# Input in parts for the first norm, and two norm chunks moved into the stage before

## The chip, the cores and the metric

The kernel runs on one core of a Trainium2 chip. The metric is device time in microseconds (us) of one execution; the figure that counts is the median of several executions. A profiled execution also has a span: the time from its first to its last recorded instruction.

## What is computed

The input is a stream `x` of 8 sequences of 256 tokens with 128 features, which passes through twelve blocks, each added back to the stream. The change touches the joints around the first and the third block, which have the same weights, and the block between them:

```
def _layernorm(x, axis=-1, eps=1e-05):
    m = jnp.mean(x, axis=axis, keepdims=True)
    v = jnp.var(x, axis=axis, keepdims=True)
    return (x - m) / jnp.sqrt(v + eps)
...
x = L0_attn_x
x = x + 0.5 * _L0_ffn_ref(_layernorm(x, axis=-1), ...)   # windowed attention + gated MLP, two layers
x = x + _L0_attn_ref(_layernorm(x, axis=-1), ...)        # linear attention: cumsum over tokens
x = x + 0.5 * _L0_ffn_ref(_layernorm(x, axis=-1), ...)   # the first block once more
...
```

The linear attention transforms q, k, v per head (a DFT over 16 features), forms `cumsum(fk*fv)` along the tokens, multiplies by `conj(fq)`, transforms back and applies an output matrix.

## The kernel before

The stream lies in SBUF as `residual` (`k.X`), 128 features on the partitions and 2048 tokens along the free axis, and is worked in four chunks of 512 tokens. Everything is float32, and each product over 512 tokens shows as two MATMUL records. The program is a plan of stages. Each stage has a hand-written instruction list for TensorE (`tensor`), ScalarE (`scalar`), VectorE (`vector`), GpSimd (`gpsimd`) and the DMA queue of SyncE (`sync`). Between stages stands a barrier: after its part of a stage each of the four compute engines raises `stage_over`, and `begin` (L2366) lets nobody start stage n before all four have. Inside a stage the order on an engine is the order of the text, and engines wait for each other by semaphores.

A `Norm` (L235) over one chunk is a chain over three engines: `center` on TensorE (L254, product with a centering matrix), `square` on ScalarE (L261), `mean` on TensorE (L257), `invert` on ScalarE (L265, a logarithm and an exponential), `finish` on VectorE (L272, one multiply). The centering and the averaging matrix are the second and third 128 columns of the constants `const`; the whole of `const` has 2552 columns.

`L0Norm` (L321) is the stage that opens the first block and, a second time, the third block. Its VectorE list first writes the four rotary tables of the attention (`make_table`, two instructions each, L715 and L716, from later columns of `const`), then finishes chunk 0, makes the shifted upper half of it (`shift_high`, L728), and finishes chunks 1 to 3. ScalarE's list opens with a load of the function table (L334) and makes the shifted lower half (`shift_low`, L644, the record L311) ahead of the last inversion. After it comes `L0Attend` (L357), whose TensorE waits for the layer's weights `L0f0` (1557 KB) and then multiplies; its first VectorE step is `rotate` (L702).

The program's opening: SyncE issues the transfers of `x`, `const`, `masks`, `cols` (small per-partition columns, the norm's epsilon among them), `tilerow`, `low`, and then of eight weight groups, `L0f0` first (L2374 to L2381). TensorE waits for `x`, `const`, `tilerow` and for `ready`; ScalarE for `x`, `const`, `cols`; VectorE for `x`, `const`, `cols`, `masks`. VectorE then converts the identity and the masks to bfloat16 (L2422, L2423) and raises `ready`. At the end of the program SyncE stores the result in four parts and waits once on each `loaded` semaphore, 14 of them.

`L0Scan` (L968) is the linear attention, the stage ahead of the second `L0Norm`. Its loop runs n = 0 to 4 with c = n - 1. TensorE projects the queries of chunk c into PSUM banks 4 and 5, the keys of chunk n into banks 0 and 1 and its values into banks 2 and 3, and then multiplies chunk c by the output matrix into bank 6 or 7 (L1014, L1015; this waits for `weighed`). ScalarE copies the keys out; VectorE multiplies keys by values (L1053, L1054, raises `keyed`), GpSimd adds the two halves (L1064, raises `added`), VectorE takes the running sum (L1044), weighs it by the queries (L1047, L1048, raises `weighed`) and adds the output to the stream (L1058, raises `done`). In the last turn, n = 4, only chunk 3 is left: queries, running sum, weighing, output, addition.

Of the kernel before, what the change touches and what calls it, by code (L numbers as in the profile page):

```python
# [132 lines left out]
class Kern:  # L133


    def __init__(self, nc, ctx, ins, out):
# [13 lines left out]
        self.whole = self.sbuf("arena", [P, self.arena_n])  # L150
        self.ps = ctx.enter_context(nc.psum_tensor("ps", [P, BANKS, BANK], F32))
# [3 lines left out]
        self.loaded = {n: self.sem(f"loaded_{n}") for n in ("x", "const", "masks", "cols", "tilerow", "low", *W_N)}  # L155
# [4 lines left out]
        self.local = self.masks_b[:, 6 * P:6 * P + SEQ]  # L160

# [73 lines left out]
class Norm(Stage):  # L235
# [47 lines left out]
    def tensor(self, eng, src_ready=None):  # L283
        for c in range(NCHUNK + 1):
# [4 lines left out]
            if c > 0:  # L289
                self.mean(eng, c - 1)  # L290
# [30 lines left out]
class L0Norm(Stage):  # L321


    def __init__(self, k):
        super().__init__(k, "l0_norm")
        self.arena.take(2 * CHUNK + 4 * 2 * SEQ)
        self.norm = Norm(k, k.X, k.X0, "eps5", self.arena.take(TOKENS), self.arena.take(TOKENS))

    def tensor(self, eng, ch):
        self.norm.tensor(eng)  # L330

    def scalar(self, eng, ch):
# [635 lines left out]
class L0Scan(Stage):  # L968


    def __init__(self, k):
# [10 lines left out]
        self.weighed, self.out, self.done = self.sig("weighed", 2 * NCHUNK), self.sig("out", NCHUNK), self.sig("done", NCHUNK)  # L982

    def tensor(self, eng, ch):
# [10 lines left out]
        for n in range(NCHUNK + 1):  # L995
# [6 lines left out]
            if n < NCHUNK:  # L1002
# [6 lines left out]
                self.project(3, n).then_inc(self.values.sem, 1)  # L1009
            if c >= 0:  # L1010
# [10 lines left out]
    def scalar(self, eng, ch):  # L1021
# [5 lines left out]
        for c in range(NCHUNK):  # L1027
            self.wait_ge(eng, self.keys, c + 1)
            S.activation(self.k1[:, chunk(c)], ps[:, 0, :], ACT.Copy).then_inc(self.copied.sem, 1)
            S.activation(self.t2[:, chunk(c)], ps[:, 1, :], ACT.Copy).then_inc(self.copied.sem, 1)  # L1030

    def vector(self, eng, ch):
# [5 lines left out]
        for n in range(NCHUNK + 1):  # L1038
# [10 lines left out]
            if n < NCHUNK:  # L1049
# [4 lines left out]
                V.tensor_tensor(t2, t2, ps[:, 3, :], ALU.mult).then_inc(self.keyed.sem, 1)  # L1054
            if c >= 0:
# [1303 lines left out]
def program(nc, ins, out, stages=tuple(range(12))):  # L2359
    with ExitStack() as ctx:  # L2360
        k = Kern(nc, ctx, ins, out)
        plan = [s for i in stages for s in ORDER[i](k)]
        for s, then in zip(plan, plan[1:]):
            s.follow(then)

# [226 lines left out]
```

## Time and profile before

| | |
|---|---|
| median of 3 executions | 2031.61 us (2028.7 to 2034.38) |
| profiled execution, its own time | 2032.69 us |
| its span | 2031.0 us, 36909 instructions |
| mean granted TensorE clock | 0.924 of full speed |
| busy share of the span | PE 83%, PEld 44%, DVE 64%, ACT 57%, POOL 29% |

PE is TensorE's matmuls, PEld its weight loads, DVE is VectorE, ACT ScalarE, POOL GpSimd, SPq the queue on which SyncE issues transfers. The busy shares are averages over some twenty stages with different limits, so they don't tell what a change at one joint is worth; that is read from the stretch around that joint: who is waited for, and what ends last before the barrier.

### The profile page before, as it was taken

The page shows a single profiled execution, that of the slowest core. Times are in us where ns is not written, and L with a number is a line of the kernel's source. Part 1 is how long each engine was busy: PE and PEld are TensorE (multiplying, and loading weights), DVE is VectorE, ACT ScalarE, POOL GpSimd, SP SyncE. Part 2 cuts the span into 40 slices and gives each one's busy share as a digit, 9 for nine tenths or more (in the row PEclk, how much of TensorE's full clock was granted, in tenths as well). Part 3 has the DMA queues.
Part 4 walks back from the last instruction along what each step waited for, and adds up shares of the span by engine and source line. Part 5 has one row for each costly group of instructions (what it writes and reads, how often), then busy time and mean ns, then how long its engine had stood idle before and what let it go on. Part 6 is the DMA issues. An engine that isn't in the chain of part 4 may idle for free.

```text
span 2031.0 us, 36909 instructions
## 1 busy us (share of the span) xinstructions
PE 1694.6 (83%) x13694; PEld 893.4 (44%) x13696; DVE 1304.0 (64%) x2619; ACT 1154.6 (57%) x2713; POOL 579.0 (29%) x727
## 2 busy tenths in 40 slices
PE   6997889798898989889587866879999677999976
PEld 2555355543455435543243322334554352455535
DVE  4875577545776577655576558457788355788745
ACT  3665356553555545555266554456887535488872
POOL 2542155201553055400364004223232001332200
PEclk8999999999999999999689977987999788699998
DMA  4000000000000000000351000024442101544300
GB/s 180 17 18 6 6 17 17 7 0 1 17 17 12 0 17 12 17 1 0 72 102 28 0 0 0 1 55 94 100 94 59 43 1 23 104 97 98 79 28 37
DMA packets 55016, 75.01 MB, mean 37 GB/s; under 512 B 5748, under 2 KB 38740, under 8 KB 54328
## 3 DMA queue, kind: packets, MB, share of 16 engines
q1 hardware_dynamic: 54840, 72.66, 15.8%
q8 instruction: 111, 1.82, 0.4%
q14 instruction: 65, 0.53, 0.1%
HBM read 46.39 MB, written 16.88 MB: 31 GB/s over the span
## 4 chain that ended last, share of the span: by engine, by line
PE 60%; DVE 15%; ACT 12%; issue 7%; POOL 4%; DMA 2%; SPq 0%; DVEq 0%; POOLq 0%; ACTq 0%
PE ps L195 55%; ACT arena L631 4%; DVE arena L1454 3%; ACT arena L1425 2%; PE ps L521 2%; DVE arena L702 2%; DVE arena L746 1%; ACT arena L268 1%; ACT arena L270 1%; PE ps L616 1%; PE ps L1333 1%; DVE arena L1463 1%; ACT arena L263 1%; DVE arena L1156 1%; DMA arena<-arena 1%
## 5 line engine op out<-in xcount | busy, mean ns | idle before, releaser
L195 PE MATMUL ps<-arena 32*64 32x128 f32 (+10 forms) x10192 | 709.8, 314 | 103.0 <-ACT arena L1425 24.6
L195 PEld LDWEIGHTS ps<-arena 128*18 128x18 f32 (+6 forms) x10192 | 404.8, 127 | 407.6 <-issue 123.5
L1454 DVE TENSOR_REDUCE arena<-ps 128x2 f32<-128x512 f32 x512 | 322.3, 686 | 90.1 <-PE ps L195 88.2
L1425 ACT ACTIVATE arena<-ps 128x512 f32<-128x512 f32 (+1 forms) x640 | 333.7, 575 | 71.3 <-PE ps L195 62.4
L195 PE MATMUL ps<-arena,w_L0f 128*128 128x512 f32 (+3 forms) x800 | 328.7, 543 | 16.9 <-DVEq L2427 9.3
L631 ACT ACTIVATE arena<-ps,arena 128x128 f32<-128x128 f32 x512 | 226.2, 460 | 134.8 <-DVE arena L748 134.8
L195 PE MATMUL ps<-arena,const 128*128 128x512 f32 (+1 forms) x528 | 186.8, 664 | 60.4 <-DVE arena L1915 22.1
L195 PEld LDWEIGHTS ps<-arena,w_L0f 128*128 128x128 f32 (+2 forms) x800 | 142.0, 192 | 142.6 <-issue 103.2
L828 POOL TENSOR_TENSOR arena<-arena 128x512 f32<-128x512 f32 x128 | 133.0, 1045 | 241.3 <-DVE arena L726 241.3
L702 DVE TENSOR_TENSOR arena<-ps,arena 128x1024 f32<-128x1024 f32 x128 | 152.5, 1206 | 10.5 <-PE ps L195 8.3
L642 ACT ACTIVATE arena<-ps 128x512 f32<-128x512 f32 x128 | 76.8, 600 | 95.2 <-DVE arena L702 92.5
L820 POOL TENSOR_TENSOR arena<-arena 128x512 f32<-128x512 f32 x64 | 81.3, 1271 | 159.0 <-DVE arena L702 156.0
L195 PEld LDWEIGHTS ps<-arena,const 128*128 128x128 f32 (+1 forms) x528 | 59.5, 163 | 149.2 <-issue 79.1
L721 DVE COPY arena<-ps 128x512 f32<-128x512 f32 x128 | 88.3, 690 | 47.7 <-PE ps L521 47.7
L746 DVE TENSOR_REDUCE arena<-ps 128x8 f32<-128x1024 f32 x64 | 78.3, 1224 | 62.5 <-PE ps L195 62.2
L631 ACT ACTIVATION_READ_ACCUMULATOR arena<-ps,arena 128x1 f32 x512 | 106.4, 208 | 0.0
L521 PE MATMUL ps<-const,arena 128*128 128x128 f32 x512 | 79.1, 277 | 29.6 <-issue 23.2
L521 PEld LDWEIGHTS ps<-const,arena 128*128 128x128 f32 x512 | 57.1, 141 | 92.5 <-issue 90.6
L1452 DVE CUSTOM_DVE_ANT_0 arena<-ps,masks_b 128x128 bf16<-128x128 f32 (+1 forms) x256 | 74.9, 353 | 33.4 <-PE ps L195 33.1
L1495 POOL CAST arena<-arena 128x32 bf16<-128x32 f32 x40 | 8.4, 209 | 283.7 <-DVE arena L1454 278.0
L821 POOL TENSOR_TENSOR arena<-arena 128x512 f32<-128x512 f32 x64 | 83.5, 1305 | 0.0
L195 PE MATMUL ps<-residual,const 128*128 128x512 f32 x96 | 58.5, 717 | 25.4 <-DVEq L2427 13.2
(229 smaller groups left out, 2141.6 us busy)
## 6 DMA issues: line engine op xcount, KB each, us to landing
scratch<-arena SPq DMA_DIRECT2D x40, 384.0 KB, 2.8
arena<-scratch SPq DMA_DIRECT2D x80, 192.0 KB
arena<-scratch SPq DMA_DIRECT2D x80, 128.0 KB
arena<-arena SPq DMA_DIRECT2D x64, 128.0 KB, 2.3
arena<-scratch SPq DMA_DIRECT2D x80, 88.0 KB
arena<-in_experts SPq DMA_DIRECT2D x16, 256.0 KB, 4.1
w_L0f<-in_L0f SPq DMA_DIRECT2D x2, 1557.0 KB, 12.2
arena<-arena SPq DMA_DIRECT2D x80, 12.0 KB
```

What stands on the lines that cost most here:

```text
L195: return self.nc.tensor.matmul(o, lhsT, rhs, start=start, stop=stop, skip_group_check=True)
L521: o = k.nc.tensor.transpose(k.ps[:, 6, (2 * j + t) * P:(2 * j + t + 1) * P], self.prob[G % 2][:, 2 * p + j, t, :], k.K("ident"))
L631: o = S.activation(self.prob[G % 2][:, j, t, :], k.ps[:, j, t * P:(t + 1) * P], ACT.Exp, bias=self.negm[G % 2][:, at:at + 1], scale=rn[:, ...
L642: self.k.nc.scalar.activation(self.sq[i], self.k.ps[:, self.block_bank(n), :], ACT.Square).then_inc(self.squared.sem, 1)
L702: self.k.nc.vector.tensor_tensor(prod.rearrange("p t (b s) -> p t b s", b=PER), x, tab, ALU.mult).then_inc(self.rotated.sem, 1)
L721: self.k.nc.vector.tensor_copy(self.probT[q % 4].rearrange("p j t s -> p (j t s)"), self.k.ps[:, 6, :]).then_inc(self.turn_copied.sem, 1)
L746: ch.did(V.tensor_reduce(self.mx[G % 2], ps[:, 0:4, 0:SEQ].rearrange("p j (t s) -> p j t s", t=2), AXX, ALU.max))
L820: G.tensor_tensor(y[:, i, :], first[:, 0, :], second[:, 1, :], ALU.add).then_inc(self.placed.sem, 1)
L821: G.tensor_tensor(y[:, i + 1, :], second[:, 0, :], first[:, 1, :], ALU.add).then_inc(self.placed.sem, 1)
L828: self.k.nc.gpsimd.tensor_tensor(pr, pr, rinv, ALU.mult).then_inc(self.scaled.sem, 1)
L1425: S.activation(self.pt[g % 4][:, e, 0:both], ps[:, self.shifted_bank(2 * g + e), 0:both], ACT.Exp, scale=self.scale).then_inc(self.exped.s ...
L1454: o = V.tensor_reduce(mx, ps[:, self.score_bank(s), :].rearrange("p (t s) -> p t s", t=2), AXX, ALU.max)
```

## The change

Two edits. First, the opening: the first 384 columns of `const` (identity, centering, averaging) are fetched ahead of everything, then `x` in its four chunks with a semaphore each, then `cols`, the rest of `const`, `masks`, `tilerow` and `low`, ten transfers in the place of six. TensorE starts the first norm on the first part of `const` and the chunk at hand; ScalarE and VectorE start on `cols`. The conversion (with `ready`) moves into VectorE's list of the first `L0Norm`, between the finishing of chunks 1 and 2; the tables move behind the finishing and shifting of chunk 0, with a wait for the rest of `const`. All other waits for the opening's transfers move to the start of the second stage (for GpSimd, to its start). The masks land at the end of the arena.

Second, the joint of `L0Scan` and the second `L0Norm`: the norm of chunks 0 and 1 is carried out in the last turn of `L0Scan`, on TensorE between the queries and the output product of chunk 3, on ScalarE behind its last copy, on VectorE between the weighing and the addition of chunk 3. The second `L0Norm` then only does chunks 2 and 3, without the table load.

```diff
 class L0Norm(Stage):
+    takes_norm = True
...
+        self.initial = self.r == 0 and k.gradual
     def tensor(self, eng, ch):
-        self.norm.tensor(eng)
+        if self.ahead:
+            self.norm.tensor(eng, first=2)
+        elif self.initial:
+            self.norm.tensor(eng, lambda eng, c: self.k.arrived(eng, f"x{c}"))
+        else:
+            self.norm.tensor(eng)
     def scalar(self, eng, ch):
         n = self.norm
-        self.k.nc.scalar.preload_act_table_set("natural_log_exp_and_others")
-        n.square(eng, 0)
-        n.square(eng, 1)
-        n.invert(eng, 0)
+        if not self.ahead:
+            self.k.nc.scalar.preload_act_table_set("natural_log_exp_and_others")
+            n.square(eng, 0)
+            n.square(eng, 1)
+            n.invert(eng, 0)
         n.square(eng, 2)
-        n.invert(eng, 1)
+        if not self.ahead:
+            n.invert(eng, 1)
...
     def vector(self, eng, ch):
         n = self.norm
+        if not self.ahead:
+            n.finish(eng, ch, 0)
+        n.wait_done(eng, 0)
+        self.attend.shift_high(eng, 0)
+        if self.initial:
+            self.k.arrived(eng, "more_const")
         for x in range(4):
             self.attend.make_table(x)
-        n.finish(eng, ch, 0)
-        n.wait_done(eng, 0)
-        self.attend.shift_high(eng, 0)
-        for c in range(1, NCHUNK):
+        if not self.ahead:
+            n.finish(eng, ch, 1)
+        if self.initial:
+            self.k.convert(eng)
+        for c in range(2, NCHUNK):
             n.finish(eng, ch, c)
...
 class L0Scan(Stage):
...
     def tensor(self, eng, ch):
...
+            if n == NCHUNK and self.next is not None:
+                self.wait_ge(eng, self.copied, 2 * NCHUNK)
+                self.wait_ge(eng, self.keyed, 2 * NCHUNK)
+                for x in range(2):
+                    self.wait_ge(eng, self.done, x + 1)
+                    self.next.norm.center(x)
+                for x in range(2):
+                    self.next.norm.mean(eng, x)
             if c >= 0:
                 self.wait_ge(eng, self.weighed, 2 * c + 2)
...
     def scalar(self, eng, ch):
...
+        if self.next is not None:
+            for x in range(2):
+                self.next.norm.square(eng, x)
+            for x in range(2):
+                self.next.norm.invert(eng, x)
...
     def vector(self, eng, ch):
...
+            if n == NCHUNK and self.next is not None:
+                for x in range(2):
+                    self.next.norm.finish(eng, ch, x)
             if c >= 0:
                 X = k.X[:, chunk(c)]
                 self.wait_ge(eng, self.out, c + 1)
...
             @block.sync
             def _(eng):
-                eng.dma_start(k.X[:], ins["x"]).then_inc(k.loaded["x"], 16)
-                eng.dma_start(k.const[:], ins["const"]).then_inc(k.loaded["const"], 16)
-                eng.dma_start(k.whole[:, 0:MASKS_N], ins["masks"]).then_inc(k.loaded["masks"], 16)
+                eng.dma_start(k.const[:, 0:at], ins["const"][:, 0:at]).then_inc(k.loaded["const"], 16)
+                for c in range(NCHUNK):
+                    eng.dma_start(k.X[:, chunk(c)], ins["x"][:, chunk(c)]).then_inc(k.loaded[f"x{c}"], 16)
                 eng.dma_start(k.cols[:], ins["cols"]).then_inc(k.loaded["cols"], 16)
+                eng.dma_start(k.const[:, at:CONST_N], ins["const"][:, at:CONST_N]).then_inc(k.loaded["more_const"], 16)
+                eng.dma_start(k.landed_masks, ins["masks"]).then_inc(k.loaded["masks"], 16)
...
             @block.tensor
             def _(eng):
...
-                for n in ("x", "const", "tilerow"):
-                    eng.wait_ge(k.loaded[n], 16)
-                eng.wait_ge(k.ready, 1)
+                k.arrived(eng, "const")
                 for n, s in enumerate(plan):
                     begin(eng, n)
+                    if n == (1 if k.gradual else 0):
+                        k.arrived(eng, *outset)
+                        eng.wait_ge(k.ready, 1)
                     s.tensor(eng, ch)
```

ScalarE's and VectorE's blocks change likewise, with the first wait on `cols`.

`outset` holds the four chunks of `x`, both parts of `const`, `cols` and `tilerow`; `arrived` waits for each named transfer, `convert` holds the two conversions, and `Norm.tensor` takes the number of its first chunk.

## Rows read from the trace of the kernel before

**Rows 1.** The page's part 4: the chain that ended last, shares by engine.
```profile
PE 60%; DVE 15%; ACT 12%; issue 7%; POOL 4%; DMA 2%; SPq 0%; DVEq 0%; POOLq 0%; ACTq 0%
```

**Rows 2.** The chain in order of time, 0 to 60 us (start us, us, what).
```profile
23.22 0.69 DVE stream L276
24.01 5.50 PE ps L195 x6
```

**Rows 3.** DMA issues of the run (count, KB each, us from issue to landing).
```profile
const<-in_const SPq DMA_DIRECT2D x1, 1276.0 KB, 7.5
residual<-in_x SPq DMA_DIRECT2D x1, 1024.0 KB, 4.9
out<-residual SPq DMA_DIRECT2D x4, 256.0 KB, 2.5
...
arena<-in_masks SPq DMA_DIRECT2D x1, 512.0 KB, 8.4
```

**Rows 4.** DMA issues again, of the stretch 3.6 to 3.9 us alone.
```profile
w_L0f<-in_L0f SPq DMA_DIRECT2D x1, 1557.0 KB, 10.6
```

**Rows 5.** Stretches: busy PE, PEld, DVE, ACT, POOL; granted clock, DMA share, GB/s.
```profile
5.00:10.00 5.00, 0.00 (x0) 0.00 (x0) 0.00 (x0) 0.00 (x0) 0.00 (x0) 1.00 1.03 420
...
25.00:30.00 5.00, 5.00 (x8) 2.07 (x7) 2.91 (x3) 1.46 (x3) 0.79 (x1) 0.52 0.00 0
```

**Rows 6.** Timeline, 0 to 45 us (start us, us, engine line op, [idle before]).
```profile
0.81 0.39 SPq L2374 DMA_DIRECT2D residual<-in_x  x1
...
10.43 1.28 ACT L334 ACT_TABLE_LOAD   x1 [10.43 <-DMA cols<-in_cols]
...
10.67 0.69 DVE L2423 CAST masks_b<-arena 128x1024 bf16<-128x1024 f32 x1
11.27 0.35 DVE L715 TENSOR_SCALAR arena<-const,cols 128x256 f32<-128x256 f32 x1
...
11.51 3.75 PE L195 MATMUL ps<-residual,const 128*128 128x512 f32 x4 [11.51 <-DVE masks_b L2423]
...
13.11 0.35 DVE L716 TENSOR_SCALAR arena<-const,cols 128x256 f32<-128x256 f32 x1
...
13.59 0.60 ACT L263 ACTIVATE arena<-ps 128x512 f32<-128x512 f32 x1 [1.88 <-PE ps L195]
...
15.29 0.60 ACT L263 ACTIVATE arena<-ps 128x512 f32<-128x512 f32 x1 [1.11 <-PE ps L195]
...
16.44 1.02 PE L195 MATMUL ps<-residual,const 128*128 128x512 f32 x2
...
18.02 0.69 DVE L276 TENSOR_TENSOR stream<-ps,arena 128x512 f32<-128x512 f32 x1 [4.56 <-ACT arena L270]
...
18.84 0.42 DVE L733 COPY arena<-stream 64x510 f32<-64x510 f32 x1
```

**Rows 7.** Timeline, 476 to 520 us: last turn of `L0Scan`, second `L0Norm`.
```profile
475.82 10.03 PE L195 MATMUL ps<-arena 128*128 128x512 f32 x23
...
483.89 1.27 POOL L1064 TENSOR_TENSOR arena<-arena 128x512 f32<-128x512 f32 x1 [5.60 <-DVE arena L1054]
...
487.79 1.98 PE L195 MATMUL ps<-arena 128*128 128x512 f32 x4 [1.94 <-DVE arena L1048]
...
489.82 0.69 DVE L1058 TENSOR_TENSOR residual<-residual,ps 128x512 f32<-128x512 f32 x1 [2.08 <-PE ps L195]
...
490.60 1.98 PE L195 MATMUL ps<-residual,const 128*128 128x512 f32 x4 [0.83 <-DVEq L2427]
...
492.52 1.12 PE L195 MATMUL ps<-arena,const 128*128 128x512 f32 x2
...
493.68 0.69 ACT L268 ACTIVATE arena<-ps,cols 128x512 f32<-128x512 f32 x1 [0.46 <-PE ps L195]
...
501.05 8.87 PE L195 MATMUL ps<-arena,w_L0f 128*128 128x512 f32 x16 [2.64 <-DVEq L2427]
```

**Rows 8.** Busy time by stretch, around the second start of the attention.
```profile
501.00:506.00 5.00, 4.95 (x8) 2.27 (x9) 2.60 (x3) 2.00 (x3) 0.01 (x1) 0.68 0.00 0
```

More of the change, by code:

```diff
@@ L150, in __init__ @@
         self.whole = self.sbuf("arena", [P, self.arena_n])
+        self.landed_masks = self.whole[:, self.arena_n - MASKS_N:self.arena_n]
         self.ps = ctx.enter_context(nc.psum_tensor("ps", [P, BANKS, BANK], F32))
@@ L154, in __init__ @@
         self.stage_over = self.sem("stage_over")
-        self.loaded = {n: self.sem(f"loaded_{n}") for n in ("x", "const", "masks", "cols", "tilerow", "low", *W_N)}
+        self.gradual = False
+        self.loaded = {n: self.sem(f"loaded_{n}") for n in ("x0", "x1", "x2", "x3", "const", "more_const", "masks", "cols", "tilerow", "low", *W_N)}
         self.ready = self.sem("tables_ready")
@@ L160, in __init__, with arrived, convert @@
         self.local = self.masks_b[:, 6 * P:6 * P + SEQ]
+    def arrived(self, eng, *names):
+        for n in names:
+            eng.wait_ge(self.loaded[n], 16)
+    def convert(self, eng):
+        V = self.nc.vector
+        self.arrived(eng, "const", "masks")
+        V.tensor_copy(self.ident_b[:], self.K("ident"))
+        V.tensor_copy(self.masks_b[:], self.landed_masks).then_inc(self.ready, 1)
     def sem(self, name):
@@ L281, in finish, with tensor @@
         h.then_inc(self.done.sem, 1)
-    def tensor(self, eng, src_ready=None):
-        for c in range(NCHUNK + 1):
+    def tensor(self, eng, src_ready=None, first=0):
+        for c in range(first, NCHUNK + 1):
             if c < NCHUNK:
@@ L288, in tensor @@
                 self.center(c)
-            if c > 0:
+            if c > first:
                 self.mean(eng, c - 1)
@@ L982, in __init__, with follow @@
         self.weighed, self.out, self.done = self.sig("weighed", 2 * NCHUNK), self.sig("out", NCHUNK), self.sig("done", NCHUNK)
+        self.next = None
+    def follow(self, stage):
+        if stage.takes_norm:
+            self.next, stage.ahead = stage, True
     def tensor(self, eng, ch):
@@ L2361, in program @@
         k = Kern(nc, ctx, ins, out)
+        k.gradual = stages[0] == 0
         plan = [s for i in stages for s in ORDER[i](k)]
@@ L2364, in program @@
             s.follow(then)
+        outset = [f"x{c}" for c in range(NCHUNK)] + ["const", "more_const", "cols", "tilerow"]
+        at = CONST["cos_q"][0]
         def begin(eng, n):
@@ L2408, in _ @@
                 ch = Chain(eng, k.scalar_step)
-                for n in ("x", "const", "cols"):
-                    eng.wait_ge(k.loaded[n], 16)
+                k.arrived(eng, "cols")
                 for n, s in enumerate(plan):
                     begin(eng, n)
+                    if n == (1 if k.gradual else 0):
+                        k.arrived(eng, *outset)
                     s.scalar(eng, ch)
@@ L2417, in _ @@
             def _(eng):
-                V = nc.vector
                 ch = Chain(eng, k.vector_step)
-                for n in ("x", "const", "cols", "masks"):
-                    eng.wait_ge(k.loaded[n], 16)
-                V.tensor_copy(k.ident_b[:], k.K("ident"))
-                V.tensor_copy(k.masks_b[:], k.whole[:, 0:MASKS_N]).then_inc(k.ready, 1)
+                k.arrived(eng, "cols")
+                if not k.gradual:
+                    k.convert(eng)
                 for n, s in enumerate(plan):
                     begin(eng, n)
+                    if n == (1 if k.gradual else 0):
+                        k.arrived(eng, *outset)
                     s.vector(eng, ch)
@@ L2432, in _ @@
                 nc.gpsimd.memset(k.minus[:], -1.0).then_inc(k.minus_set, 1)
-                eng.wait_ge(k.loaded["const"], 16)
+                k.arrived(eng, *outset)
                 for n, s in enumerate(plan):
```

## The prediction

> **What bounds the kernel now.** I read the page's chain first: TensorE has 60% of the chain that ended last, but DVE, ACT and plain waiting have 34% [rows 1], and that is where joints between stages show. Next the chain in order of time for the start: the stretch before the attention's first product at 24.01 us ends with VectorE's last `finish` at 23.22 [rows 2]. The timeline says what fills it [rows 6]: nothing computes before 10.43 us, when the last awaited transfer (`cols`) lands; conversions and tables follow on VectorE, TensorE begins at 11.51, the first square at 13.59. So the opening is 10.5 us of fetching and then 12.5 us of norm (24.01 - 11.51), in series. The transfers are no later than their bytes: `x` lands at 0.81 + 4.9 = 5.7 us [rows 3, 6], and the engines then move 420 GB/s [rows 5]. The second joint is read from the timeline around 490 us [rows 7]: the output product of the last chunk starts at 487.79, its addition at 489.82, the next norm at 490.60, the attention at 501.05. In those 10.45 us the norm's chain runs alone, while TensorE had nothing to do from 485.85 (475.82 + 10.03) to 487.79.
>
> **Opening, transfers.** Ten issues stand where six did; an issue takes 0.39 us and more [rows 6], so with gaps I take 0.46 and the weights are issued 4 x 0.46 = 1.8 us later. Bytes in the queue ahead of `L0f0` stay the same, and it landed 10.6 us after its issue at about 3.7, at 14.3 us, with transfers in flight all along [rows 4, 5], so I leave it at 14.3. When do the parts land? A 256 KB transfer of the same shape as a chunk of `x` lands 2.5 us after its issue [rows 3]. The first 384 columns of `const` (192 KB), issued at 0.81, land at 3.3 to 3.7 by that. A megabyte of `x` took 4.9 us and a quarter 2.5, so 0.8 us per further 256 KB; at 420 GB/s it is 0.62. With x0 at 1.27 + 2.5 and 0.6 for the part of `const` ahead, so 4.4, and 0.62 each: x1 at 5.0, x2 at 5.6, x3 at 6.2, `cols` at 6.3. The rest of `const` and the masks end where the same bytes ended before: issued one and two pitches after `x`, 1.27 + 7.5 = 8.8 and 1.73 + 8.4 = 10.1 [rows 3]. I take 6.3 for `cols`; its bounds are 5.7 (when all of `x` lands today) and 7.0 (0.8 us per chunk).
> By the Trainium skill, DMA: Bandwidth & Descriptors, section Measured, transfers should be batched to 1 MiB or more to reach 75% of the peak, which speaks against cutting `x` in four. The stretch from 5 to 10 us shows 420 GB/s with transfers of 512 to 1557 KB queued behind each other [rows 3 to 5], so here the queue overlaps them; were each paid singly, the sum would be that of the third rival below.
>
> **Opening, engines.** TensorE: two centers cost 3.75 us at the start (four matmuls) and 1.98 us at 490.60 [rows 6, 7]; by their lengths that is the lower and the higher of the clock's two levels, 1.2 and 2.4 GHz. By 16.44 two matmuls take 1.02, so the clock rose some 4.6 us after the first work [rows 6]. After the change center 0 runs from 4.4, center 1 follows, both done by 8.2 (4.4 + 3.75). ScalarE: the table load waits for `cols`, 6.3 to 7.6 (1.28); the first square at 7.6, the second at 8.2. Today the second square waits 1.11 us for center 1 [rows 6]; that is gone, and I allow 0.2 for a mean that runs at the low clock. So the chain of squares and inversions is that of today moved: first `finish` at 7.6 + (18.02 - 13.59) - 1.1 + 0.2 = 11.15, last one possible at 7.6 + (23.22 - 13.59) - 0.9 = 16.35.
> VectorE's new order, with starts apart as today [rows 6]: `finish` 0 at 11.15, 0.75 with its drain; `shift_high` 0.5; tables, eight instructions from 11.27 to 13.46, 2.2; `finish` 1, 0.7; conversions 0.75 (masks landed at 10.1, long before); `finish` 2, 0.7; that is 16.75, so `finish` 3 starts 0.4 later than the 16.35 of ScalarE's chain and ends at 17.45. The attention starts at 17.55 in the place of 24.01: **6.45 us less**. `L0f0` at 14.3 has 3.2 us to spare; without this cover each us of its delay would cost one. Waits for `ready` and `outset` at the second stage are met by 16.05 and 10.3. GpSimd's wait for all parts holds back nothing, as its first work here is inside the attention. Bounds: 3.2 if TensorE stays at the low clock through the norm (second rival), 7.1 if `cols` lands at 5.7.
>
> **The joint behind the linear attention.** Added there: centers and means of chunks 0 and 1 (eight matmuls), two squares, two logarithms, two exponentials, two `finish`. TensorE is free from 485.85 and all it waits for is done by then (`keyed`, the last of it, by 483.89, when GpSimd's last addition starts). Centers 485.85 to 487.57 (0.43 a matmul at 2.4 GHz); squares at 486.95 and 487.75; means 487.6 to 489.3. The output product of chunk 3 is queued behind them and starts at 489.3, not 487.79: 1.5 us later. Only its addition waits for it. ScalarE: logarithm 1.16 us after the mean's start [rows 7], at 488.75; it takes 0.69, so the exponentials start at 489.5 and 490.75 and end at 491.4. VectorE: the two `finish` stand ahead of the addition of chunk 3 and queue it: `finish` 1 at 491.4 to 492.0, addition 492.0 to 492.7, next stage at 492.8 against 490.60: **2.2 us longer**.
> The second `L0Norm` then has from its start S: center 2, square at S + 1.1 (no table load in front), mean at S + 1.8, logarithm S + 2.95, exponential S + 3.7, `shift_low`, logarithm 3 at S + 4.75, exponential S + 5.45 to 6.1, last `finish` S + 6.15 to 6.85, attention at S + 6.95 in the place of S + 10.45: **3.5 us less**. Tables and shift on VectorE (2.7 us) hide under the first inversion. Net 1.3 us. No row shows a norm pair in that slot; its bounds are 0 (output product and `finish` 1 both 0.65 later) and 2.2 (the tail grows only by the two `finish`, 1.3).
>
> **The rest.** SyncE waits on 18 semaphores at the end, not 14: the stores land 2.5 us after an issue [rows 3] and little is left behind that, so 0.1. Where the masks land costs nothing. Both attentions start after TensorE sat idle, and the clock then is low for a while, differently long: granted 0.52 of full in one 5 us stretch, 0.68 in the other [rows 5, 8], so 0.8 us of full-clock work either way. I take zero.
> **Sum:** 2032.69 - 6.45 - 1.3 + 0.1 = 2025.0 for the profiled execution, which stands 1.1 above the median of the three; against the median, 2031.61 - 7.65 = **2024.0 us**.
>
> **Rivals.** (1) The joint gives nothing: the lengthened tail and a lower clock at the attention's start eat the 3.5 us. Then 2031.61 - 6.45 + 0.1 = 2025.3. For it: the output product is pushed back and the idle gap of TensorE before the attention grows from 2.6 to 3.2 us; against it: all steps have rows.
> (2) The opening stays at the low clock, since TensorE's work is now spread between arrivals: sixteen matmuls at 0.86, twice the 0.43, half of them behind squares: 4.4 + 16 x 0.86 + 0.3 of waiting = 18.5 for the last mean, 2.3 more to the end of `finish` 3, 20.8; gain 3.2 + 1.3, **2027.2**. For it: the matmuls of today's opening were slow for 4.6 us. Against: the new gap between center 1 and mean 0 is a few tenths.
> (3) The parts are paid one behind the other at 2.5 us each, which would make it **slower**: first part 3.3, chunks 5.8 to 13.3, `cols` 15.8, rest of `const` (1084 KB, as `x`, 4.9) 20.7, masks 24; conversions then end at 24.8, the last `finish` at 26.2, but `L0f0` only at 29.5 (1557 KB in 5.5), the attention at 29.6, 5.6 us later than now; with the joint 2031.61 + 5.6 - 1.3 + 0.1 = **2036.0**. It decides from 1.9 us per added transfer on (7.65 / 4). The 420 GB/s speak against it. By the rule cited above from the Trainium skill, DMA: Bandwidth & Descriptors, it would go this way.
> (4) The change does what it says but later stages move: their granted clock depends on when TensorE was idle, and the three runs already lie 5.7 us apart. It moves the time by up to 2.5 us either way, around the same centre.
>
> **How the numbers follow.** Forecast 2024.0 with what (4) does to it, 0.66; (1) 0.14; (2) 0.15; (3) 0.05. The forecast's bounds are sums of the bounds above: 6.45 + 2.2 and a little more (7.1 + 2.2 = 9.3) with 2.5 of drift give 2019.8, and (2) with 2.0 of drift gives 2029.2; beyond lie (3) and the outer drift. Range 2019.8 to 2029.2. About 0.3%, 6.1 us, is what a measurement of this kernel can tell from no change, so faster means under 2025.5: of the forecast 0.52 (drift carries the rest over), of (1) 0.08, of (2) 0.02, together 0.62. Slower, over 2037.7, only (3) with drift: 0.02. The rest, 0.36, is the same.
>
> **What would show it.** Right: `cols` landing near 6.3, the first square near 7.6, the attention's first product near 17.5 with VectorE ending last; in the tail the output product starting 1.5 us after VectorE's weighing and the second norm lasting 7 us. Wrong: chunks of `x` landing 2 us apart; `L0f0` after 17.5; matmuls of the opening 0.85 apart beyond 10 us; `finish` 1 of the tail waiting beyond 491.5 by the old clock.

## The result and the profile after

| | before | after |
|---|---|---|
| median of 20 executions each, on the same chip | 2034.41 us (2028.7 to 2043.06) | 2024.55 us (2019.09 to 2037.39) |
| profiled execution, its own time | 2032.69 us | 2023.33 us |
| its span | 2031.0 us | 2021.6 us |
| mean granted TensorE clock | 0.924 | 0.928 |

The ratio of after to before is 0.9964, with a 95% interval of 0.9948 to 0.998: some 7.3 us less, between 4.1 and 10.6. The chain that ended last keeps its shape: the page of after, its part 4, shares by engine (before: [rows 1]).

```profile
PE 61%; DVE 15%; ACT 11%; issue 7%; POOL 3%; DMA 1%; SPq 0%; DVEq 0%; POOLq 0%; ACTq 0%
```

**The opening.** The timeline of after, 0 to 33 us; columns as in [rows 6], which it answers:

```profile
0.81 0.39 SPq L2431 DMA_DIRECT2D const<-in_const  x1
1.26 1.84 SPq L2433 DMA_DIRECT2D residual<-in_x  x4
3.14 0.43 SPq L2434 DMA_DIRECT2D cols<-in_cols  x1
...
5.09 4.10 PE L208 MATMUL ps<-residual,const 128*128 128x512 f32 x4 [5.09 <-DMA residual<-in_x]
...
8.58 1.28 ACT L357 ACT_TABLE_LOAD   x1 [8.58 <-DMA cols<-in_cols]
...
9.87 1.08 ACT L276 ACTIVATE arena<-ps 128x512 f32<-128x512 f32 x2
...
10.52 2.07 PE L208 MATMUL ps<-arena,const 128*128 128x512 f32 x2 [1.33 <-ACT arena L276]
...
12.39 1.75 PE L208 MATMUL ps<-residual,const 128*128 128x512 f32 x2
...
12.63 0.69 ACT L281 ACTIVATE arena<-ps,cols 128x512 f32<-128x512 f32 x1 [1.68 <-PE ps L208]
...
14.09 0.69 DVE L289 TENSOR_TENSOR stream<-ps,arena 128x512 f32<-128x512 f32 x1 [14.09 <-ACT arena L283]
...
19.89 0.69 DVE L289 TENSOR_TENSOR stream<-ps,arena 128x512 f32<-128x512 f32 x1 [0.39 <-ACT arena L283]
...
20.68 8.99 PE L208 MATMUL ps<-arena,w_L0f 128*128 128x512 f32 x16 [2.64 <-DVEq L2488]
```

The attention starts at 20.68 us in the place of 24.01 [rows 2]: 3.33 us earlier. The table load, ScalarE's first work, waits for `cols` until 8.58; the first two matmuls of `mean` take 2.07 us, the lower level of the clock, and the two of the third center behind them still 1.75.

The 3.33 us fall into three stretches [rows 6]. The table load starts 1.85 us earlier (8.58, not 10.43). From there to the first square it takes 1.29 us and not 3.16, as the first center is done by then and no conversion stands ahead of it. From the first square to the attention it takes 10.81 us and not 10.42, so 0.39 are lost again.

The DMA issues of after over the whole run (count, KB each, median us from issue to landing), against [rows 3]:

```profile
const<-in_const SPq DMA_DIRECT2D x1, 1084.0 KB, 7.5
residual<-in_x SPq DMA_DIRECT2D x4, 256.0 KB, 5.4
...
arena<-in_masks SPq DMA_DIRECT2D x1, 512.0 KB, 8.7
...
const<-in_const SPq DMA_DIRECT2D x1, 192.0 KB, 2.4
...
cols<-in_cols SPq DMA_DIRECT2D x1, 31.5 KB, 5.4
```

The first part of `const` lands at 0.81 + 2.4 = 3.2; `cols` at 3.14 + 5.4 = 8.5. Of the four chunks, read one by one from their own issues, the first lands at 5.0, the others at 7.0, 7.7 and 8.4. The 256 KB rows are no longer 2.5 us: queued together, the first takes 3.7 and the median is 5.4.

Busy time by stretch of after, columns as in [rows 5], which they answer (the last line is for the drift, below):

```profile
0.00:5.00 5.00, 0.00 (x0) 0.00 (x0) 0.00 (x0) 0.00 (x0) 0.51 (x5) 1.00 0.42 126
5.00:10.00 5.00, 4.10 (x4) 1.00 (x4) 0.00 (x0) 1.41 (x2) 0.00 (x0) 1.00 0.93 352
3.50:4.00 0.50, 0.00 (x0) 0.00 (x0) 0.00 (x0) 0.00 (x0) 0.00 (x0) 1.00 0.34 57
170.00:200.00 30.00, 24.30 (x240) 15.57 (x237) 16.78 (x32) 18.65 (x50) 4.30 (x4) 0.99 0.01 1
```

The last two figures of a line are the DMA share and GB/s. In the first 5 us the transfer engines move 126 GB/s (before: 218), with a dip to 57 GB/s from 3.5 to 4.0 us, when six transfers have been issued and a seventh follows at 3.62.

**The joint.** The timeline of after, 461 to 520 us, against [rows 7]:

```profile
483.15 1.88 PE L208 MATMUL ps<-residual,const 128*128 128x512 f32 x4
...
484.53 0.68 DVE L1099 TENSOR_TENSOR arena<-arena,ps 128x512 f32<-128x512 f32 x1
...
484.87 1.98 PE L208 MATMUL ps<-arena,const 128*128 128x512 f32 x4
...
486.69 1.88 PE L208 MATMUL ps<-arena 128*128 128x512 f32 x4
...
488.65 0.69 DVE L289 TENSOR_TENSOR stream<-ps,arena 128x512 f32<-128x512 f32 x1 [0.55 <-ACT arena L283]
489.25 0.68 DVE L1112 TENSOR_TENSOR residual<-residual,ps 128x512 f32<-128x512 f32 x1
...
490.03 1.98 PE L208 MATMUL ps<-residual,const 128*128 128x512 f32 x4 [1.47 <-DVEq L2488]
...
497.00 7.66 PE L208 MATMUL ps<-arena,w_L0f 128*128 128x512 f32 x16 [3.11 <-DVEq L2488]
```

The output product starts at 486.69, 1.48 us after the weighing has ended (484.53 + 0.68), where before has 0.05; the addition stands behind the second `finish`. From the last weighing's start to the next norm it is now 5.50 us, and the norm lasts 497.00 - 490.03 = 6.97. Together 12.47 us, where before took 13.99 (its last weighing starts at 487.06, a row among those left out of [rows 7], its attention at 501.05): 1.52 us less.

**Where the 9.36 us between the two profiled executions lie.** By the starts of the same ScalarE instructions in both traces, after leads by:

| at (us) | 80 to 450 | second attention | 536 | 607 | 818 | 1019 | 1260 | 1433 | 1655 | 1800 | end |
|---|---|---|---|---|---|---|---|---|---|---|---|
| lead (us) | 2.25 | 4.05 | 5.0 | 6.6 | 5.1 | 6.2 | 2.3 | 4.4 | 8.3 | 9.9 | 9.4 |

Up to 536 us, where the last edited stage and the attention behind it are over, 5.0 us are won. The other 4.4 come and go in stages whose code is unchanged.

Of the opening's 3.33 us only some 2.1 are left from 41 us on. Sixteen small matmuls of the first attention show where they go, a row of before and the same of after (timelines from 0 to 45 us):

```profile
37.61 1.92 PE L195 MATMUL ps<-arena,const 128*32 128x512 f32 x16 [1.91 <-ACT arena L642]
```

```profile
33.85 3.24 PE L208 MATMUL ps<-arena,const 128*32 128x512 f32 x16 [2.47 <-ACT arena L673]
```

Ahead of these matmuls after leads by 3.8 us, behind them and the next two by 2.1. The granted clock is 0.55 in after from 34 to 37 us and 1.00 in before from 37.6 to 39.5. The same matmuls take 2.35 to 3.61 us in eleven of the fourteen traces here, also in `joint_only` below, which has the opening of before and loses 1.65 us there as after does; 1.92 stand in before and in two others. So the edit of the opening isn't needed for this loss, and every lead here that is read against this one trace of before, behind 41 us, contains it.

### The profile page after: what moved, and what is told of

Same layout as the page of the kernel before. It is cut to its first block, busy times and chain, and to the rows that moved or that the text cites. A ratio compares the mean times of both kernels' runs of the same rounds, so it can differ in the third digit from the quotient of the medians.

```text
span 2021.6 us, 36933 instructions
## 1 busy us (share of the span) xinstructions
PE 1693.5 (84%) x13696; PEld 892.5 (44%) x13696; DVE 1302.1 (64%) x2619; ACT 1154.1 (57%) x2712; POOL 579.3 (29%) x727
## 4 chain that ended last, share of the span: by engine, by line
PE 61%; DVE 15%; ACT 11%; issue 7%; POOL 3%; DMA 1%; SPq 0%; DVEq 0%; POOLq 0%; ACTq 0%
PE ps L208 57%; ACT arena L662 4%; DVE arena L1508 3%; ACT arena L1479 2%; PE ps L552 2%; DVE arena L733 2%; DVE arena L777 1%; ACT arena L281 1%; ACT arena L283 1%; PE ps L647 1%; DVE arena L1517 1%; DVE arena L752 1%; PE ps L1387 1%; DVE arena L1210 1%; DVE arena L840 1%
## 5 line engine op out<-in xcount | busy, mean ns | idle before, releaser
L208 PE MATMUL ps<-arena 32*64 32x128 f32 (+10 forms) x10192 | 709.0, 313 | 99.2 <-ACT arena L1479 24.5
## 6 DMA issues: line engine op xcount, KB each, us to landing
w_L0f<-in_L0f SPq DMA_DIRECT2D x2, 1557.0 KB, 12.6
```

What stands on the lines that cost most here:

```text
L208: return self.nc.tensor.matmul(o, lhsT, rhs, start=start, stop=stop, skip_group_check=True)
```

## The experiments

Two questions stood open. `cols` landed 2.3 us later than forecast: does each transfer pay a price of its own, or each piece of memory, or does cutting the input cost once, however fine? And the lead behind 536 us: is it drift of the clock, or does it follow from the edits? The experiments stand by question; in time, `x_by_rows`, `x_one_in_pieces`, `cols_first` and `after_again` came first.

### The same kernel again

> The changed kernel itself once more, for a second profile of the same instructions. Between the two first profiles the start of the attention of the third block came 4.05 us earlier, but the end 9.4 us. If the other 5 us are drift of the clock in stages with the same instructions, a second profile of the changed kernel agrees with the first to 0.2 us up to 24 us and then moves apart from it by several microseconds either way at joints between stages, with the mean granted clock. If they are a gain that the change brings, the two profiles agree within 1 us to the end.

> The changed kernel a third time, beside the kernel above on one chip. Its opening has had the attention at 20.68 and 20.38 with the mean of chunk 0 at the lower clock (2.07 and 2.08 us), and at 18.85 where the same opening had that mean at the higher one (1.13 us). If the clock of that one product decides, the start of the attention falls in one of these two places with the length of the mean; the joint takes 12.47 us from VectorE's last weighing to the attention whatever the clock did before. Total: 0.995 to 0.998 of before.

No edit. The first repeat took 2027.14 us. It stays within 0.5 us of after until 170 us, is 3.9 behind at 190 to 235, 2.6 at 450, ahead of it for a while later and 3.8 behind at the end. The stretch 170 to 200 us of this repeat, to be read against the last line of after's stretches, and one row of its timeline there:

```profile
170.00:200.00 30.00, 25.35 (x228) 16.84 (x224) 14.26 (x26) 16.18 (x47) 4.30 (x4) 0.82 0.00 1
```

```profile
186.82 3.78 PE L208 MATMUL ps<-arena,const 128*128 128x512 f32 x4
```

Same code, same place: the granted clock is 0.82 in the place of 0.99. The same four matmuls, at 185.07 in the trace of after, took 1.98 us there and 3.78 here. So a lead of 4 us in a stage that nobody edited comes from the clock alone. That some of after's lead follows from the edits isn't excluded, but nothing asks for it.

The second repeat, in twelve executions, has a median of 2032.63 us and a ratio of 0.9993 (0.9966 to 1.002), outside the 0.995 to 0.998 that were expected; by itself it would be called no change. The joint takes 12.48 us in it and 12.47 in the first repeat, as expected. Its opening shows the other clock, in the timeline from 0 to 21 us:

```profile
8.50 1.28 ACT L357 ACT_TABLE_LOAD   x1 [8.50 <-DMA cols<-in_cols]
...
10.45 1.13 PE L208 MATMUL ps<-arena,const 128*128 128x512 f32 x2 [1.34 <-ACT arena L276]
...
17.79 1.28 DVE L289 TENSOR_TENSOR stream<-ps,arena 128x512 f32<-128x512 f32 x2
...
19.17 2.44 PE L208 MATMUL ps<-arena,w_L0f 128*128 128x512 f32 x3 [2.83 <-DVEq L2488]
```

The transfer is as late as in after, but the first `mean` takes 1.13 us, not 2.07, and the attention starts at 19.17, 4.84 us earlier than before. TensorE had been idle just as long ahead of it (1.34 and 1.33 us), so no row of the opening tells which level an execution will get. The last two `finish` (17.79) follow each other without a wait for ScalarE, whose last exponential has ended at 18.16: with the clock up, VectorE ends last.

**What the clock does to the total.** Over the 20 runs of after, time and mean granted clock have a correlation of -0.93, at 12.6 us per 0.01. A line through the runs of the kernel before in the same comparison (23 of them, 17 for `cols_first`) lets each kernel be read at equal clock:

| kernel | median us | ratio (95%) | at equal clock, us |
|---|---|---|---|
| `after_third` | 2032.63 | 0.9993 (0.9966 to 1.002) | -6.1 +- 0.5 |
| `opening_only` | 2032.66 | 0.997 (0.9948 to 0.9992) | -4.5 +- 0.6 |
| `joint_only` | 2036.25 | 0.9993 (0.9967 to 1.002) | -1.9 +- 0.6 |
| `cols_first` | 2023.56 | 0.9942 (0.9919 to 0.9964) | -8.6 +- 0.7 |
| `cols_first_warm` | 2027.24 | 0.9972 (0.9948 to 0.9995) | -8.8 +- 0.3 |

The last column takes out any effect that the change itself has on the clock. In `after_third` the mean clock was 0.920 where before had 0.9225, in `cols_first` 0.923 against 0.9205: no common direction, but such an effect isn't excluded. The errors are the scatter of that kernel's runs alone; the line adds 0.4 to 0.5. `cols_first` and `cols_first_warm` stand in different comparisons. Single runs can't be read so: the five that have a line lie between -5.2 (`x_by_rows`) and -12.8 (`x_whole`). With that, the column agrees to within 2 us with what the traces show step by step, which the raw medians don't.

### Each edit alone

```diff
 # opening_only: L0Scan.follow
-        if stage.takes_norm:
-            self.next, stage.ahead = stage, True
+        pass
 # joint_only: the transfers, waits and the first L0Norm of before
-        k.gradual = stages[0] == 0
+        k.gradual = False
```

> The changed kernel without the second edit: the linear attention ends as before, the second norm does all four chunks and loads its table. The first attention starts 3.3 us earlier than before as in the changed kernel (20.7), its lead is 2 to 3 us when the linear attention begins, and from the output product of its last chunk to the second attention it takes as long as before, 13.26 us (501.05 - 487.79). Total 2 to 3 us below before, less than single runs differ; if the later stages' gain of 4 to 5 us belonged to the opening, it would be 7 or more.

> The changed kernel without the first edit: transfers, waits, conversions and tables as before, the two norm chunks in the last turn of the linear attention. The first attention starts at 24.0 as before. The linear attention ends about 2.0 us later (from VectorE's weighing of the last chunk to its addition 5.3 us in the place of 3.4), the second norm takes 7.0 us from first center to the attention in the place of 10.45, so 1.5 us in all are won there. Total 1 to 2 us below before; a loss at the joint (the rival) would show as an unchanged distance from the weighing to the second attention.

The opening alone, timeline from 0 to 24.5 us, and of the same kernel from 478 to 502 us:

```profile
8.18 1.28 ACT L357 ACT_TABLE_LOAD   x1 [8.18 <-DMA cols<-in_cols]
...
10.12 1.13 PE L208 MATMUL ps<-arena,const 128*128 128x512 f32 x2 [1.58 <-ACT arena L276]
...
18.85 6.22 PE L208 MATMUL ps<-arena,w_L0f 128*128 128x512 f32 x10 [2.83 <-DVEq L2487]
```

```profile
482.70 0.68 DVE L1098 TENSOR_TENSOR arena<-arena,ps 128x512 f32<-128x512 f32 x1
...
496.69 5.81 PE L208 MATMUL ps<-arena,w_L0f 128*128 128x512 f32 x9 [2.64 <-DVEq L2487]
```

The joint alone, timeline from 478 to 502 us:

```profile
488.47 0.68 DVE L1100 TENSOR_TENSOR arena<-arena,ps 128x512 f32<-128x512 f32 x1
...
490.63 1.88 PE L208 MATMUL ps<-arena 128*128 128x512 f32 x4
...
500.94 1.55 PE L208 MATMUL ps<-arena,w_L0f 128*128 128x512 f32 x3 [3.10 <-DVEq L2487]
```

Weighing to attention is 13.99 us without the joint's edit (482.70 to 496.69) and 12.47 with it (488.47 to 500.94), to the hundredth what the profiled executions of before and after show. The joint's term is thus settled at 1.52 us. The opening alone starts the attention at 18.85, 5.2 us earlier, and keeps a lead of 4.1 us from 41 to 450 us; 20.7 and 2 to 3 had been expected. At equal clock the two edits give 4.5 and 1.9, together 6.4, and both at once 6.1: within these errors they add, as edits 470 us apart should. A correction belongs here: before's own opening, in the joint alone, starts the attention at 23.44, 0.57 us earlier than in [rows 2], again by clock.

### What cutting the input costs

```diff
 # after                       4 transfers of 512 tokens, rows of 2 KB
 # x_by_rows
-  eng.dma_start(k.X[:, chunk(c)], ins["x"][:, chunk(c)])
+  eng.dma_start(k.X[32 * c:32 * c + 32, :], ins["x"][32 * c:32 * c + 32, :])
 # x_by_every_fourth
+  eng.dma_start(k.X[c:P:4, :], ins["x"][c:P:4, :])
 # x_one_in_pieces: one transfer, each row in four pieces of 2 KB
+  eng.dma_start(k.X[:].rearrange("p (c s) -> p c s", c=NCHUNK),
+      ins["x"].rearrange("p (c s) -> p c s", c=NCHUNK)[:, :, 0:CHUNK])
 # x_whole (1 transfer), x_halves (2 of 1024 tokens), x_eighths (8 of 256)
+  eng.dma_start(k.X[:], ins["x"])
```

> The changed kernel with x still fetched in four transfers, but cut by partitions (32 rows of 8 KB each) and not by tokens (128 rows of 2 KB each); every center waits for all four. In the changed kernel the column constants landed at 8.6 us where the sum had 6.3. Row theory: the engines starve because short rows (1.5 and 2 KB) reach them at some 115 rows a microsecond; with rows of 8 KB the four quarters land together near 6.0, the columns near 6.2 and ScalarE's table load starts there, not at 8.58; first square at about 8.2 (center 0 starts at 6.0, 2.1 us to its square). Transfer theory: each transfer added costs some 0.75 us whatever its shape, so the columns still land near 8.5.

> The changed kernel with x in one single transfer, but of 512 pieces of 2 KB (the rows in memory are padded behind every 512 tokens, so no piece can be joined to the next); every center waits for it. Row theory: x lands near 8.4 and the columns near 8.5 as with four transfers, since the number of pieces is the same. Transfer theory: three transfers fewer, so the columns land near 6.3 and the table load starts there.

> The changed kernel with x in one transfer of 128 rows of 8 KB behind the first part of the constants; every center waits for it. The single transfer of 512 pieces of 2 KB brought the columns at 7.4 us, four transfers of 128 such rows at 8.0 and 8.6 in two profiles. If short pieces cost as much as added transfers do, the columns land near 6.3 here, the sum's value, and ScalarE's table load starts there; center 0 starts at about 6.1 and the first square at 8.2. If only the number of transfers matters, the columns land at 7.4 again.

> The changed kernel with x in two transfers of 1024 tokens (128 rows of 4 KB each); a center waits for the half it reads. If both costs add (0.37 us for a transfer, 2.9 ns for a piece, from the three runs before), the columns land near 7.0, and center 0 starts at about 5.4. If a transfer's first rows are slow whatever follows (each starts with a ramp of about a microsecond), the columns land at 7.4 or later.

> The changed kernel with x in four transfers of 32 rows of 8 KB, as in the kernel cut by partitions, but each takes every fourth partition; there the 32 partitions of a transfer were neighbours and a row of 8 KB took 600 ns, twice the 309 of the kernel before, so that run told nothing of the number of transfers. If neighbours did that, a row takes 309 ns again. If the number of transfers then delays the columns, they land at 7.4 or later; if only the length of the pieces and the neighbours did, they land near 6.6, as with x in one transfer.

> The changed kernel with x in eight transfers of 256 tokens (128 rows of 1 KB each); a center waits for two. Columns so far: 6.6 with one transfer, 7.9 with two, 8.0 to 8.6 with four. If cutting is what delays them, they land at 9.5 or later here (1024 pieces at some 115 a microsecond from 2.5 us on would be 11.4), the table load starts then, and the attention starts 1 us or more later than 20.7. If not, the issue of four more transfers (1.9 us at most) is hidden and they land at 8.6 again.

All six keep the order: first part of `const`, `x`, `cols`, the rest. From each timeline, the start of the table load, which waits for `cols`:

| `x` is fetched as | table load at (us) | `mean` 0 takes (us) | attention at (us) |
|---|---|---|---|
| 1 transfer, rows of 8 KB | 6.59 | 1.91 | 19.57 |
| 1 transfer, pieces of 2 KB | 7.46 | 1.73 | 20.31 |
| 4 transfers, every fourth partition, 8 KB | 7.75 | 1.14 | 19.94 |
| 2 transfers, 4 KB | 7.88 | 1.12 | 18.55 |
| 4 transfers, 2 KB (the change, two executions) | 8.08, 8.58 | 2.08, 2.07 | 20.38, 20.68 |
| the same, two more (one is `opening_only`) | 8.18, 8.50 | 1.13, 1.13 | 18.85, 19.17 |
| 8 transfers, 1 KB | 8.45 | 2.07 | 20.48 |
| 4 transfers, 32 neighbouring partitions, 8 KB | 8.62 | 1.02 | 20.65 |

The attention is compared only for cuts by tokens (1, 2, 4 and 8 transfers); with pieces or by partitions the norm can start on no chunk before all of `x` is there.

By rows was inconclusive, as it changed a second thing. Its stretches show more of the transfer engines busy than in after, for no more moved in the 10 us (232 GB/s on average, after 239):

```profile
0.00:5.00 5.00, 0.00 (x0) 0.00 (x0) 0.00 (x0) 0.00 (x0) 0.51 (x5) 1.00 0.66 159
5.00:10.00 5.00, 1.43 (x2) 0.84 (x3) 0.00 (x0) 1.28 (x1) 0.00 (x0) 1.00 1.02 305
```

By its packets one 8 KB row took 600 ns there against 309 ns in before, where a transfer spans all partitions. Taking every fourth partition brings the 309 ns back, and the table load comes at 7.75, the price of four transfers with long rows. Then a price of its own falls in both forms. Paid per transfer, eight parts would be later than four by at least as much as four than one, 9.5 or more; they are no later (8.45). Paid per piece, one transfer in 512 pieces would be as late as four transfers of the same pieces; it is 0.6 to 1.1 earlier. Halves, for which 7.0 stood with both prices added, came at 7.88. So every cut tried costs 0.9 us or more, and none more than about 2 (6.59 against 8.6). Each row but those of the change is one execution, on three chips in all, and the four of the change lie 0.5 us apart: the step from one transfer to a cut stands clear of that, the order among the cuts hardly. That is a size without a mechanism. In the half microsecond from 3.5 to 4.0 us, where after moves 57 GB/s, the trace of `x_whole` has 426; what causes the dip was not isolated and stays open.

What it means for the edit: with `x` whole behind the first part of `const`, the norm can start at 6.5 on all chunks at once, and the attention starts at 19.57 with a slow `mean` 0, against 20.38 and 20.68 for four parts with such a one. Most of that is the clock again: the first `finish` starts at 13.46, against 13.60 and 14.09, and TensorE's matmuls are short from 12.4 us on, against 14.1 and 14.0. With halves the attention starts at 18.55 against 18.85 and 19.17, each with a fast `mean` 0. So fetching `x` in four, one part of the change, lost a few tenths of a us here, hardly more than the 0.3 by which two of its own executions differ. A large part of the gain came from not waiting for the masks and the rest of `const` any longer: with `x` in one transfer in both, the table load starts at 6.59 in this order and at 10.43 in that of before [rows 6].

### The small transfer first

```diff
 # cols_first
+                eng.dma_start(k.cols[:], ins["cols"]).then_inc(k.loaded["cols"], 16)
                 eng.dma_start(k.const[:, 0:at], ins["const"][:, 0:at]).then_inc(...)
...
-                eng.dma_start(k.cols[:], ins["cols"]).then_inc(k.loaded["cols"], 16)
 # cols_first_warm, besides
+                eng.wait_ge(k.blanked, 1)
+                for _ in range(5):
+                    k.mm(k.ps[:, 7, 0:256], k.blank[:, 0:P], k.blank)
...
+                nc.vector.memset(k.blank, 1.0).then_inc(k.blanked, 1)
```

> The changed kernel with the column constants issued first of all. If ScalarE's wait for them is what holds the opening (table load at 8.58, first square at 9.87), the table load starts near 3 us, the first square follows center 0 (x0 lands some 0.3 us later, at 5.4, so the square at about 7.5) and the attention starts 1.5 to 2.2 us earlier than 20.68, at about 18.8, with VectorE or TensorE ending last. If TensorE at its lower clock or the arrival of the second chunk of x holds it, less than 0.5 us is won. The total: 0 to 2 us below the changed kernel, less than its runs differ from each other.

> The kernel with the columns first, and five matmuls of 256 columns on a tile of ones ahead of TensorE's first wait, so that it works while the first transfers are under way. With the columns first alone, the two centers took 3.81 us, the first logarithm started at 10.94 and the attention at 18.67. If TensorE's lower clock is what is left, the centers take about 2 us, the first logarithm starts near 8.5 and the attention near 16.7, no earlier, since the weights land 10.9 us after an issue at 5.74. If the arrival of the chunks or VectorE's list holds it, the attention stays between 18 and 18.7. Total 1 to 3 us below the kernel with the columns first, which single runs can't show.

`cols` first, timeline from 0 to 24 us:

```profile
2.51 1.28 ACT L357 ACT_TABLE_LOAD   x1 [2.51 <-DMA cols<-in_cols]
...
5.38 3.81 PE L208 MATMUL ps<-residual,const 128*128 128x512 f32 x4 [5.38 <-DMA residual<-in_x]
...
7.46 0.60 ACT L276 ACTIVATE arena<-ps 128x512 f32<-128x512 f32 x1 [3.67 <-PE ps L208]
...
10.94 0.69 ACT L281 ACTIVATE arena<-ps,cols 128x512 f32<-128x512 f32 x1 [1.11 <-PE ps L208]
...
18.67 5.63 PE L208 MATMUL ps<-arena,w_L0f 128*128 128x512 f32 x9 [2.64 <-DVEq L2488]
```

The table load is done by 3.8, and the first square now waits for TensorE, 2.4 us earlier than in after. The attention starts at 18.67, 2.0 us earlier than in after and 5.3 earlier than in before, with a slow `mean` 0 in all three (1.91, 2.07 and 1.55 us). This version beats the kernel before with a ratio of 0.9942 (0.9919 to 0.9964).

The same with throwaway products on a tile of ones ahead of TensorE's first wait, 0 to 21 us:

```profile
1.26 4.63 PE L209 MATMUL ps<-arena 128*128 128x256 f32 x10 [1.26 <-DVE arena L2484]
2.66 1.28 ACT L358 ACT_TABLE_LOAD   x1 [2.66 <-DMA cols<-in_cols]
...
6.00 2.65 PE L209 MATMUL ps<-residual,const 128*128 128x512 f32 x4
...
8.49 1.12 PE L209 MATMUL ps<-arena,const 128*128 128x512 f32 x2
9.65 0.69 ACT L282 ACTIVATE arena<-ps,cols 128x512 f32<-128x512 f32 x1 [0.36 <-PE ps L209]
...
17.30 4.08 PE L209 MATMUL ps<-arena,w_L0f 128*128 128x512 f32 x5 [2.91 <-DVEq L2493]
```

After 4.63 us of products the four matmuls of the centers take 2.65 us, partly a wait for chunk 1, in the place of 3.81, and `mean` 0 takes 1.12. A fast `mean` 0 came without such products too (`after_third`, `opening_only`); centers as short came only here, in one execution. The attention starts at 17.30 (forecast 16.7), 1.4 us earlier than without them; the logarithm at 9.65, for which 8.5 was expected. `L0f0` lands at about 17.0, so its cover is nearly used up, and little more is to be had here without fetching it earlier. In the whole time the 1.4 us are not seen (-8.8 against -8.6 at equal clock). Of the two, `cols_first` needs fewer instructions. At equal clock both stand some 2.5 us below `after_third`; their raw intervals and that of after overlap.

## Why the prediction came out as it did

The forecast was 2024.0 us, 7.65 below before; measured were 2024.55 and a ratio worth 7.3. The direction and the range held, and so did the mechanism of the joint. The sum came out closer than its terms: the opening gave less than forecast, as its landings and the cost of the low clock were mis-sized, and in the profiled execution the drift of the clock filled the rest. That the number is so close is luck.

- **The issue pitch** of 0.46 us held (0.81, 1.26, then 1.88 for the four of `x`), and so did the first part of `const`: 3.2 us, forecast 3.3 to 3.7.
- **The landings failed.** "I take 6.3 for `cols`; its bounds are 5.7 ... and 7.0": it landed at 8.1 to 8.6 in four executions, outside the bounds. The step that misled was x0 at 1.27 + 2.5 and 0.6, with 0.62 us for each further chunk at 420 GB/s. The 2.5 us row was of stores far from the start, and the 420 GB/s of a stretch with long rows already in flight; the chunks landed about 2, 0.7 and 0.7 us apart, the first at 5.0, so "chunks of `x` landing 2 us apart", a sign of being wrong, showed once. The whole transfer in that place, at 6.59, is what my bandwidth argument describes; the cutting costs 1.5 to 2 us on top. The third rival, each part paid singly, didn't come either: `cols` at 15.8 was forecast by it. The rule cited from the Trainium skill, DMA: Bandwidth & Descriptors, section Measured, stands there beside transfers issued from GpSimd. For these of SyncE it agrees in its direction, with 6.59 against 8.08 to 8.58, but eight parts at 8.45 show no price per part.
- **The rest of `const`, masks and `L0f0`** landed at 3.62 + 7.5 = 11.1, 12.8 and 16.7 in the place of 8.8, 10.1 and 14.3. All had cover and cost nothing. I gave `L0f0` 3.2 us to spare; 4.0 were left in after, as the attention itself came later.
- **The engines' chain.** From the table load to the first square 1.29 us (forecast 1.3). From the first square to the attention I forecast 9.95 us. With `mean` 0 at the high clock it is 9.37 in `after_third` (19.17 - 9.80) and 9.38 in `opening_only`, with the low 10.81 in after and 11.00 in the first repeat. "I allow 0.2" for the low clock was too little: it costs 1.4 to 1.6 in all, 0.94 of them at `mean` 0 (2.07 - 1.13). That VectorE ends last, with `finish` 3 some 0.4 us behind ScalarE's chain, held with the high clock: in `after_third` it starts at 18.39, 0.23 behind. With the low clock it didn't: there the last `finish` waits for ScalarE, 0.39 us in after and 0.58 in the first repeat, so VectorE's new order cost nothing.
- **The opening's sum** was 6.45 and is 3.3, 3.6, 4.8 and 5.2 in four executions. After's 3.33 is worked out by 6.45 - 2.27 (first square at 9.87, not 7.6) - 0.86 (10.81, not 9.95). The second rival gave 3.2 for this term, by sixteen matmuls at 0.86. Half of its mechanism came in after and in the first repeat: eight matmuls were slow, those of the first two centers, of `mean` 0 and of the third center, and "matmuls of the opening 0.85 apart beyond 10 us", a sign of being wrong, showed in both. But it explains the smaller part: its number was met mainly through the landing.
- **The joint** went as worked out: output product 1.43 us later (forecast 1.5; 1.48 behind the weighing's end, not 0.05), tail longer by 1.96 (2.2), second norm 6.97 (6.95), idle gap 3.11 (3.2); net 1.52 against 1.3. The tail came out shorter since the second `finish` ended its wait for ScalarE sooner. The first rival, that the joint gives nothing, fell on the traces of after, both repeats and `joint_only`.
- **What lies around the span** is 1.73 us against 1.69; of the 0.1 allowed for the four added waits at the end, no more than these 0.04 shows, and the spans are rounded to 0.1.
- **The drift** of 2.5 us either way was too small. Four us come and go in 20 us of one stage, and the runs of after lie over 18 us. Whether it has the same centre stays open: the two comparisons of the change give 0.9964 and 0.9993, and the equal-clock column, where the change gives 6.1 and its two edits 4.5 and 1.9, takes such a shift out.

## What to carry to other kernels

Ask for each early transfer whose first consumer has the longest way to go, and issue that one first: here 31.5 KB ahead of everything else were worth some 2 us, more than any way of cutting the large ones. Don't price a transfer at the program's start by the bandwidth that a later row shows: here every way of cutting `x` delayed what stood behind it by 0.9 to 2 us. Whether the cut pays once the small tile comes first was not run. When an edit is worth less than the spread of the clock, measure its own stretch between two fixed instructions, in several executions, and read totals beside their mean clock.

## What was not expected of the hardware

- Four transfers of 32 neighbouring partitions each take 600 ns for a row of 8 KB, four of every fourth partition 309 ns.
- Cutting 1 MB at the start delays the small tile behind it by 1.3 us in two parts, 1.5 to 2.0 in four and 1.9 in eight. The delay is against one transfer; all but the four-part figure are single executions. From 3.5 to 4.0 us the engines move 57 GB/s with four parts and 426 with one.
- One and the same program, on one core, has a mean granted clock that differs from run to run, and its time goes with it, by 12 to 15 us per 0.01. From 10 to 15 us the granted clock of before reads 1.00, while four matmuls at 11.51 take 3.75 us that take 1.98 at 490.60; in the opening their length tells the level, not that column.
